# Moved steps, nine gather buffers in the tail, and maxima read back in larger pieces

## The diff under test

- Constants that place work in the steps are changed, among them the loads of sorted blocks (`LOADB`, one step earlier), the sums' store (`SUMS_OUT`, one step before their load), the query and key rows (`ASSEMBLE`), the addition of two groups (`PAIR`), the rotation, the values, the projection, and the last batches' softplus and power.
- The dense experts of batch 14 start at step 530 and not 541 (the projection of batch 15 starts at step 541, before at 538); those of batch 15 start at 560 and not 566. Their weights are loaded 16 steps ahead and not 5.
- From batch 6 on, the gathers of a final use a ring of nine buffers: the three of before and six that lie in `raw`, `sh`, two of `qa` and two of `ka`. For these batches a gather is issued six to eight steps before its addition; before it was two.
- The maxima are laid out in DRAM so that two DMAs of two pieces of 4 KB read a group's rows; before it was four DMAs of pieces of 128 bytes.

```diff
--- before.py
+++ after.py
@@ -30,19 +30,19 @@
 
 QK = ((-23, -22), (-18, -17), (-11, -7), (-5, -1))
 SHUFFLE = (2, 2, 2, 2)
-ROPE = (1, 1, 1, 3, 3)
+ROPE = (1, 1, 1, 2, 2)
 PARTS_OUT = 5
-V = ((10, 12), (15, 17))
+V = ((11, 12), (17, 19))
 XT_LOAD = -41
 X_LOAD = 43
 
-ASSEMBLE = -6
+ASSEMBLE = -4
 M_SPLIT, M_OUT, M_IN = (-1, -1, 2)
 EVAC = 24
-SUMS_OUT, SUMS_IN, RECIP, REC_OUT, REC_IN, SCALE = (2, 2, 5, 5, 6, 8)
-PAIR = 11
-BIASX = 55
-PROJ = ((58, 61), (65, 65))
+SUMS_OUT, SUMS_IN, RECIP, REC_OUT, REC_IN, SCALE = (1, 2, 5, 5, 6, 8)
+PAIR = 9
+BIASX = 56
+PROJ = ((61, 61), (62, 65))
 RESIDUAL = (61, 65)
 VAR1 = 66
 NORM1 = (68, 68)
@@ -53,33 +53,35 @@
 TOP2 = (74, 75)
 RANK = 77
 PLACE = 77
-SCATTER = (78, 79, 80, 81, 82, 83, 84, 85)
-UP = (77, 78)
-GATE = 83
-DOWN = (87, 89)
-BASE_OUT = 93
+SCATTER = (78, 79, 80, 81, 82, 83, 84, 84)
+UP = (76, 77)
+GATE = 85
+DOWN = (87, 87)
+BASE_OUT = 97
 
 EXPS = 76
 SOFTPLUS = (78, 99)
 POW = 104
 
-LAST_EXPS, LAST_SOFTPLUS, LAST_POW = (78, (80, 81), 85)
-
-LOADB, TURNB, UPB, GATEB, DOWNB, STOREB = (-2, 0, 1, 2, 3, 4)
+LAST_EXPS, LAST_SOFTPLUS, LAST_POW = (76, (77, 78), 79)
+
+LOADB, TURNB, UPB, GATEB, DOWNB, STOREB = (-3, 0, 1, 2, 3, 4)
 
 
 
 GROUPS = (6, 6, 2)
-BLOCKS_AT = ((90, 4.0, 25, 250, 4.0), (92, 2.0, 27, 146, 3.0), (92, 1.0, 11, 103, 2.0))
-FINALS_AT = ((278, 13), (158, 5), (125, 6))
+BLOCKS_AT = ((90, 4.0, 25, 252, 4.0), (92, 2.0, 27, 146, 2.0), (92, 1.0, 11, 103, 2.0))
+FINALS_AT = ((278, 13, 6, 356, 13), (158, 5, 6, 300, 5), (126, 5, 2, 156, 6))
 
 
 DENSE = 2
-DENSE_AT = ((93, 1), (86, 1))
-LOADD, GATED, DOWND = (-5, 1, 2)
-WEIGHTS, VAR3, NORM3, OUTD = (0, 24, 25, 27)
-BASE_IN, GATHER, ADD, VAR2, NORM2, OUT = (-1, (1, 2, 2, 4), (3, 4, 5, 6), 6, 8, 9)
-LATE, PREP, PADS = 11, (18, 20, 22, 24), 40
+DENSE_AT = ((82, 1), (80, 1))
+LOADD, GATED, DOWND = (-16, 1, 2)
+WEIGHTS, VAR3, NORM3, OUTD = (-1, 21, 23, 24)
+
+BASE_IN, GATHER, ADD, VAR2, NORM2, OUT = range(6)
+FINAL_STEPS = ((-1, (1, 2, 2, 4), (3, 4, 5, 6), 6, 8, 9), (2, (0, 0, 1, 1), (6, 7, 8, 9), 9, 10, 11))
+LATE, PREP, PADS = (14, (21, 23, 25, 27), 43)
 
 WARM = (5, 6, 4, 4, 5)
 NG = 3
@@ -98,8 +100,11 @@
 JMAX, TMAX = max(NBLOCKS), 2 * max(GROUPS)
 BLOCK_OF = {32 * LAST_OF[g] + (at + int(j * per) if j < n else at2 + int((j - n) * per2)): FIRST_BLOCK[g] + j
             for g, (at, per, n, at2, per2) in enumerate(BLOCKS_AT) for j in range(NBLOCKS[g])}
-FINAL_OF = {32 * LAST_OF[g] + at + int(k * per): LAST_OF[g] + 1 - GROUPS[g] + k
-            for g, (at, per) in enumerate(FINALS_AT) for k in range(GROUPS[g])}
+FINAL_OF = {32 * LAST_OF[g] + (at + int(k * per) if k < n else at2 + int((k - n) * per2)): LAST_OF[g] + 1 - GROUPS[g] + k
+            for g, (at, per, n, at2, per2) in enumerate(FINALS_AT) for k in range(GROUPS[g])}
+
+NGG, NGL = 3, 9
+FIRST_LATE = 4 * GROUPS[0]
 DENSE_OF = {32 * (SPARSE + k) + at + x * per: E * k + x for k, (at, per) in enumerate(DENSE_AT) for x in range(E)}
 
 
@@ -143,9 +148,22 @@
     return BLOCK_OF.get(s - at, -1)
 
 
-def final_due(s, at):
-
-    return FINAL_OF.get(s - at, -1)
+def final_due(s, step, t=0):
+
+    for kind, steps in enumerate(FINAL_STEPS):
+        at = steps[step][t] if step in (GATHER, ADD) else steps[step]
+        b = FINAL_OF.get(s - at, -1)
+        if b >= 0 and (b >= GROUPS[0]) == (kind == 1):
+            return b
+    return -1
+
+
+def gathered(k):
+
+    if k < FIRST_LATE:
+        return k % NGG, k // NGG + 1
+    i, n = (k - FIRST_LATE) % NGL, (k - FIRST_LATE) // NGL + 1
+    return i, n + (len(range(i, FIRST_LATE, NGG)) if i < NGG else 0)
 
 
 def dense_due(s, at):
@@ -228,7 +246,7 @@
     slp = sb("slp", [128, 7, H])
     slc = sb("slc", [128, 1])
     negm = sb("negm", [128, 2, 4, 4])
-    mp = sb("mp", [128, 2, 4, 2, 4])
+    mp = sb("mp", [128, 2, 2, 2, 2, 4])
     mT = sb("mT", [128, 2, 32])
     lgT = sb("lgT", [128, 128])
     pvs = sb("pvs", [128, 6, T])
@@ -278,7 +296,7 @@
 
     bd = sb("bd", [128, E])
     comb = sb("comb", [128, 2, DENSE, 4, E])
-    gg = [sb(f"gg{i}", [128, 2, C]) for i in range(3)]
+    gg = [sb(f"gg{i}", [128, 2, C]) for i in range(NGG)]
     bs = [sb(f"bs{i}", [128, 4, C]) for i in range(2)]
 
     pS = ps("pS", [128, 2, T])
@@ -288,7 +306,7 @@
 
     d_part = [dr(f"d_part{i}", [2, H, D, 2, T], F32) for i in range(2)]
     d_bias = [dr("d_qbias", [2 * NBOUND, H, T], F32), dr("d_kbias", [2 * NBOUND + 2, H, T], F32)]
-    d_m = dr("d_m", [2, 4, 4, 2, 4, 32], F32)
+    d_m = dr("d_m", [2, 4, 2, 4, 4, 32], F32)
     d_sum = [dr(f"d_sum{i}", [4, T], F32) for i in range(2)]
 
 
@@ -304,6 +322,8 @@
     bias2 = [yb[0][0:E + 1, 0, :], yb[0][0:E + 1, 1, :], yb[1][0:E + 1, 0, :]]
 
     raw_q, sh_q = (gg[i][:, :, :].rearrange("p k c -> p (k c)") for i in range(2))
+    ggl = [x[:, :, :] for x in gg] + [x[:, :].rearrange("p (k c) -> p k c", k=2) for x in (raw, sh)]
+    ggl += [x[0][:, i, :].rearrange("p (k c) -> p k c", k=2) for x in (qa, ka) for i in range(2)]
     parts_q = bs[0][:, :, :].rearrange("p (k t) c -> p k (t c)", k=2)
     hot = ee[:, 1, 0, 0:H]
     bpos = ee[:, 0, 0:4, :].rearrange("p a t -> p (a t)")[:, 0:30 * 64].rearrange("p (r e) -> p r e", e=64)
@@ -327,7 +347,7 @@
     out_w = [sem(f"out_w{i}") for i in range(2)]
     y_w = [sem(f"y_w{i}") for i in range(3)]
     bs_in = [sem(f"bs_in{i}") for i in range(2)]
-    gg_in = [sem(f"gg_in{i}") for i in range(3)]
+    gg_in = [sem(f"gg_in{i}") for i in range(NGL)]
     xg_in = [sem(f"xg_in{i}") for i in range(NX)]
     wb_in = [sem(f"wb_in{i}") for i in range(4)]
     qk_in = [sem(f"qk_in{i}") for i in range(4)]
@@ -449,15 +469,14 @@
 
         def m_out(g):
             e.wait_ge(s_mT, g + 1)
-            e.dma_start(d_m[g % 2].rearrange("a h p t i -> (a h p t) i"), mT[:, g % 2, :]).then_inc(m_w[g % 2], 16)
+            e.dma_start(d_m[g % 2].rearrange("r a t k i -> k (r a t) i"), mT[:, g % 2, :]).then_inc(m_w[g % 2], 16)
 
         def m_rows_in(g):
             i = g % 2
             e.wait_ge(m_w[i], 16 * (g // 2 + 1))
-            for j in range(4):
-                r0 = 64 * (j % 2) + 62
-                e.dma_start(qa[g % 4][r0:r0 + 2, j // 2, :].rearrange("p (t a i) -> p t a i", t=4, a=4),
-                            d_m[i][:, j].rearrange("a p t i -> p t a i")).then_inc(m_in[i], 16)
+            for c in range(2):
+                e.dma_start(qa[g % 4][64 * c + 62:64 * c + 64, :, :],
+                            d_m[i][2 * c:2 * c + 2].rearrange("p a t k i -> p (a t k i)")).then_inc(m_in[i], 16)
 
         def sums_out(g):
             e.wait_ge(s_ev, g + 1)
@@ -652,7 +671,7 @@
 
         def turned_wait(d):
             g = d // 8
-            e.wait_ge(m_in[g % 2], 64 * (g // 2 + 1))
+            e.wait_ge(m_in[g % 2], 32 * (g // 2 + 1))
 
         def turned_rows(d, k):
             if d > 0:
@@ -937,13 +956,14 @@
         def m_split(g):
             i = g % 2
             e.wait_ge(s_max, 16 * g + 16)
-            link(e.tensor_copy(mp[:, i, :, 0, :].bitcast(F32R), negm[:, i, :, :]))
-            linked()
-            link(e.tensor_tensor(mp[:, i, :, 1, :].bitcast(F32R), negm[:, i, :, :], mp[:, i, :, 0, :], ALU.subtract))
+            n_ = negm[:, i, :, :].rearrange("p (a c) t -> p c a t", c=2)
+            link(e.tensor_copy(mp[:, i, :, 0, :, :].bitcast(F32R), n_))
+            linked()
+            link(e.tensor_tensor(mp[:, i, :, 1, :, :].bitcast(F32R), n_, mp[:, i, :, 0, :, :], ALU.subtract))
             linked()
             if g > 1:
                 e.wait_ge(m_w[i], 16 * (g // 2))
-            e.transpose(mT[:, i, :], mp[:, i, :, :, :].rearrange("p h a t -> p (h a t)")).then_inc(s_mT, 1)
+            e.transpose(mT[:, i, :], mp[:, i, :, :, :, :].rearrange("p c r a t -> p (c r a t)")).then_inc(s_mT, 1)
 
         def reciprocals(g):
             e.wait_ge(sum_in[g % 2], 16 * (g // 2 + 1))
@@ -1188,10 +1208,11 @@
             if t == 0:
                 e.wait_ge(s_act, GROUP_OF[b] + 1)
                 e.wait_ge(bs_in[b % 2], 16 * (b // 2 + 1))
-            e.wait_ge(gg_in[k % 3], 32 * (k // 3 + 1))
-            link(e.scalar_tensor_tensor(x_, gg[k % 3][:, 0, :], wts[:, b, 0, t:t + 1], x_, ALU.mult, ALU.add))
-            linked()
-            e.scalar_tensor_tensor(x_, gg[k % 3][:, 1, :], wts[:, b, 1, t:t + 1], x_, ALU.mult, ALU.add).then_inc(s_add, 1)
+            i, n = gathered(k)
+            e.wait_ge(gg_in[i], 32 * n)
+            link(e.scalar_tensor_tensor(x_, ggl[i][:, 0, :], wts[:, b, 0, t:t + 1], x_, ALU.mult, ALU.add))
+            linked()
+            e.scalar_tensor_tensor(x_, ggl[i][:, 1, :], wts[:, b, 1, t:t + 1], x_, ALU.mult, ALU.add).then_inc(s_add, 1)
             e.wait_ge(s_add, k + 1)
             link(e.bn_stats(st[:, 1, t, :], x_))
 
@@ -1328,7 +1349,7 @@
             if (b := due(s, GATE)) >= 0:
                 gate(b)
             for t in range(4):
-                if (b := final_due(s, ADD[t])) >= 0:
+                if (b := final_due(s, ADD, t)) >= 0:
                     add_experts(b, t)
```

(18 more changed lines are left out.)

## The program it belongs to

```python
q, k, v = split(x @ qkv_w.T)                # 16 heads of 16; q and k are then rotated (RoPE)
attn = (q @ k.T) * SCALE + alibi            # alibi: min(j - i, 0) * slope[h] * 8, no causal mask
out  = softmax(attn) @ v
x = layernorm(x + out @ proj_w.T + proj_b)
shared = silu(x @ sW1 + sb1) @ sW2 + sb2
act = sqrt(softplus(x @ routing_W.T + expert_bias))   # 8 experts, each token takes its best two
y[e] = silu(x @ rW1[e] + rb1[e]) @ rW2[e] + rb2[e]
x = layernorm(x + shared + sum over the two best of act[e] * y[e])
```

## Baseline

| | |
|---|---|
| time, median of 3 runs | 1664.29 us (1664.18 to 1665.5) |
| the profiled execution's own time | 1663.59 us |
| its span | 1661.8 us |
| TensorE busy (PE) | 1458.4 us (88%) |
| VectorE busy (DVE) | 1171.7 us (71%) |
| ScalarE busy (ACT) | 1019.3 us (61%) |
| GpSimd busy (POOL) | 723.9 us (44%) |
| chain that ended last | PE 51%, DVE 15%, SPq 14%, DMA 10%, issue 6% |

### Its profile

How to read it: one execution, slowest core, us unless ns; L and a number is a source line. 1 busy time by engine, 2 the same in 40 slices (tenths; PEclk the granted TensorE clock), 3 DMA queues, 4 the chain that set the end, 5 groups by cost and what they waited for, 6 DMA issues and landing times.

```text
span 1661.8 us, 33130 instructions
## 1 busy us (share of the span) xinstructions
PE 1458.4 (88%) x11110; PEld 801.2 (48%) x11110; DVE 1171.7 (71%) x2631; ACT 1019.3 (61%) x1742; POOL 723.9 (44%) x655
## 2 busy tenths in 40 slices
PE   7987999999999889899999899988888999896467
PEld 4433444444444435555555544454455555564345
DVE  7665777878778787666666677857776577645674
ACT  1465666666767656666677576666566587675242
POOL 2233353635545343541535253533666344255630
PEclk8789899999999989999999999999999899998789
DMA  7334243434343324454545433443566566686531
GB/s 208 115 109 147 91 124 101 129 108 132 102 123 116 115 92 141 132 175 139 178 138 165 130 120 116 128 139 120 166 214 222 177 217 209 192 257 212 168 106 51
DMA packets 185349, 242.00 MB, mean 146 GB/s; under 512 B 67239, under 2 KB 104190, under 8 KB 185182
## 3 DMA queue, kind: packets, MB, share of 16 engines
q1 hardware_dynamic: 154746, 181.18, 36.4%
q0 software_dynamic: 10752, 29.37, 5.4%
q10 hardware_dynamic: 19684, 29.33, 5.0%
HBM read 152.53 MB, written 91.44 MB: 147 GB/s over the span
## 4 chain that ended last, share of the span: by engine, by line
PE 51%; DVE 15%; SPq 14%; DMA 10%; issue 6%; POOL 2%; ACT 2%; POOLq 0%; ACTq 0%; DVEq 0%
PE pS L641 15%; PE pV L683 9%; PE pG L707 6%; DVE negm L932 5%; PE pG L729 3%; PE pG L716 3%; SPq L390 2%; DMA xg<-d_x 2%; PE pS L647 2%; DMA d_rec<-scr 2%; PE pG L810 2%; SPq L459 2%; PE pG L818 2%; SPq L499 1%; DMA d_sum<-pvs 1%
## 5 line engine op out<-in xcount | busy, mean ns | idle before, releaser
L932 DVE TENSOR_REDUCE negm<-pS 128x1 f32<-128x512 f32 x1024 | 659.6, 683 | 336.4 <-PE pS L647 329.6
L1368 ACT ACTIVATE ee<-pT,slp 128x512 f32<-128x512 f32 x1024 | 649.0, 684 | 216.8 <-PE pT L668 215.2
L641 PE MATMUL pS<-ka,qa 62*128 62x512 f32 x1024 | 485.4, 509 | 81.0 <-DVE negm L932 68.3
L662 PE MATMUL pT<-qa,ka 64*128 64x512 f32 x1024 | 480.9, 504 | 0.2 <-ACT ee L1368 0.2
L641 PEld LDWEIGHTS pS<-ka,qa 62*128 62x128 f32 x1024 | 198.4, 194 | 330.0 <-issue 312.8
L683 PE MATMUL pV<-ee,vv 128*32 128x512 f32 (+1 forms) x2048 | 286.8, 633 | 0.0
L647 PE MATMUL pS<-mAB,tri 64*128 64x64 bf16 x2048 | 243.6, 200 | 0.0
L668 PE MATMUL pT<-mAB,tri 64*128 64x64 bf16 x2048 | 239.9, 198 | 0.0
L1555 POOL TENSOR_TENSOR raw<-raw,rope 128x512 f32<-128x512 f32 x61 | 78.2, 1282 | 330.0 <-DVE sh L966 329.9
L662 PEld LDWEIGHTS pT<-qa,ka 64*128 64x128 f32 x1024 | 195.6, 191 | 4.5 <-issue 3.1
L647 PEld LDWEIGHTS pS<-mAB,tri 64*128 64x128 bf16 x2048 | 119.8, 99 | 139.6 <-issue 107.3
(11 more groups left out here) (186 smaller groups left out, 2192.8 us busy)
## 6 DMA issues: line engine op xcount, KB each, us to landing
d_part<-parts SPq DMA_DIRECT2D x63, 512.0 KB, 2.8
qa<-d_part SPq DMA_DIRECT2D x378, 64.0 KB
wb<-in_wb SPq DMA_DIRECT2D x77, 256.5 KB
xg<-d_x SPq DMA_DIRECT2D x77, 256.0 KB, 2.9
d_y<-yb ACTq DMA_DIRECT2D x77, 256.0 KB, 2.6
ka<-d_part SPq DMA_DIRECT2D x128, 128.0 KB
xT<-in_xT SPq DMA_DIRECT2D x16, 512.0 KB
ka<-d_part SPq DMA_DIRECT2D x128, 64.0 KB
```

Source lines behind the costliest of these rows:

```text
L641: e.matmul(pS[:, k, :], qa[g % 4][r, i, t * 128:t * 128 + 128].bitcast(F32R), ka[g % 4][r, i, :].bitcast(F32R), start=True, stop=False)
L662: e.matmul(pT[:, k, :], ka[g % 4][r, i, kt * 128:kt * 128 + 128].bitcast(F32R), qa[g % 4][r, i, :].bitcast(F32R), start=True, stop=False)
L932: e.tensor_reduce(negm[:, g % 2, j, t + k:t + k + 1], pS[:, k, :], AX, ALU.max, negate=True).then_inc(s_max, 1)
L1368: e.activation(ee[:, k, d % 7, :], pT[:, k, :], ACT.Exp, scale=slp[:, 6, h:h + 1]).then_inc(s_exp, 1)
```

## Timing with the edit

The edit saved 4.7% of the run time.

The changed kernel takes 1584.41 us, median of 4 runs (1581.88 to 1586.73), against 1664.24 us before; the ratio is 0.9532, with a 95% interval of 0.9493 to 0.957. That is about 80 us faster. The forecast was 1622 us.

The account below looks back on a forecast made before the run. TensorE was taken to set the pace to the end of attention, then VectorE's and GpSimd's queue order. From 1664 us, 30 for the tail and 12 for the body gave 1622, 8 times in 10 between 1600 and 1648.

Parts of the forecast that it names:

- 30 us for the tail: Tail, behind the last row maximum: earlier projection and a shorter way to batch 15's experts give about 30 us.
- Together 12 us: Body: fewer TensorE waits for sorted blocks (37.7 us) and row maxima (68.3 us) give 12 us.
- a third: Body: block loads one step earlier take away about a third of TensorE's 37.7 us of waits for sorted blocks.
- falls only slightly: Body: TensorE's 68.3 us of waits for row maxima fall slightly, from two loads less per group and no store wait.
- The projection near 1542, 17 us earlier: Tail: batch 15's projection starts near 1542 us, before at 1559.2, as gathers no longer block GpSimd.
- 35 us: Tail: from last sums scaled by 1522.6 us to GpSimd's pair addition at 1557.8; not counted whole.
- VectorE now meets some of those experts' gates before the last scaling: Tail: batch 14's experts' gates come ahead on VectorE, so the projection gains 17 us, not the whole 35.
- Without those ... I estimate 45: Tail, projection to batch 15's experts: 45 us, before 58, without batch 14's additions and with gathers landed ahead.
- What follows stays at 45 us: Tail's end, behind the start of batch 15's experts: experts, norm and store stay at 45 us.
- The way to the other side: Body: late query and key rows cost 1 us in each of 64 groups, 1686 us; slower by over 0.2%: chance 0.07.

## Looking back

### Why the prediction was wrong

The forecast was 1622 us with a range of 1600 to 1648; 1584.41 us was measured. The direction was right. Both terms of the sum were mis-sized, in opposite directions: 12 us for the body, the stretch from the first to the last row maximum, which gave 69.3, and 30 us for the tail behind it, which gave 12.9.

**The main cause.** Most of the gain, 69.3 of the 81.7 us between the two spans, comes before the last row maximum, and the larger part of that from SyncE's queue, which was late: TensorE's waits for sorted blocks, which this queue loads, fell from 37.7 to 3.4 us, and SyncE's issuing fell from 14% to 5% of the chain that ended last. Undoing three changes to this queue in the changed kernel (block loads one step earlier, the sums' store one step before their load, the maxima by two loads and not four) brought it back to 1646.15 us, 57 us by the ratios; making these three alone in the kernel before gave 41.5 us (1624.92 us, a ratio of 0.9738, interval 0.9703 to 0.9774), 37.5 of them in the body by the trace. A fourth change acts on the same queue: with the query and key rows assembled at the old step, ahead of the block loads, the changed kernel took 1599.43 us, a ratio to the kernel before of 0.9656 in place of 0.9532, and its body was 9.9 us longer.

**"Together 12 us" for the body.** This term failed, by a factor of almost six. Three things were missing in it. First, the forecast took "a third" of the waits for blocks (37.7 us) to go; in the changed kernel 3.4 us are left. One change alone does little for them: an earlier load step alone left 25.3 of the 38.7 us of the whole run, the two larger loads of maxima alone 37.5, these two and the earlier sums' store together 12.8. Second, a wait of TensorE was counted at its own length. In the trace before, after 2.29 us of waiting for a block, the granted clock fell from 1.00 to below 0.6, and a score matmul took 0.79 us, not 0.49; in batch 9 alone this is 4.2 us of busy time for the same 723 matmuls. Over the body, 45 us of idle time and 24 us of busy time went. Third, the forecast let SyncE's relief (two loads less per group, no wait for the sums' store) act only on the waits for row maxima, which "falls only slightly". Those did, from 68.3 to 63.7 us. But the four loads of maxima held SyncE for 2.6 us in each of 64 groups, which the forecast did not add up: 167 us of issue time became 45. In the kernel before, with two larger loads and nothing else, that gave 21.7 us, while TensorE's waits for blocks stayed at 37.5 us; by which way is not shown beyond this, that most of what the body lost there was busy time of TensorE, 11.8 of 13.8 us.

**The rest of the body.** Some of the gain is not SyncE's queue. In batches 3 to 6, which have no blocks, a batch took 75.0 to 75.9 us before and 74.9 to 75.6 us with the three queue changes alone, but 73.1 to 73.9 us in the changed kernel, and 73.2 to 74.7 us when the three are undone in it. With the rows assembled at the old step they stay at 73.2 to 73.7 us, so it is not that step. Something among the other moved steps (values, rotation, projection, pair, down) gives about 1.7 us a batch. Which of them was not tried and stays open.

**"The projection near 1542, 17 us earlier."** This step failed too: counted from the last row maximum, the projection of the last batch starts 6.8 us later (116.0 us, before 109.2), not earlier. The chain that ends the last batch's attention runs over three engines: VectorE scales the last sums, GpSimd adds a pair of groups, TensorE projects. The step went wrong already in the reading of this chain in the trace before. The forecast saw 35 us to be had, from the last sums scaled "by 1522.6 us" to GpSimd's addition of the pair at 1557.8. But the scaling that ends at 1522.6 us is the last but one of 64. The last, which the pair needs as well, started at 1544.21 and ended at 1547.06, so the pair stood behind gathers in GpSimd's in-order queue for 10.7 us, not 35. Nine buffers did shorten that, to 4.8 us (1484.2 to 1489.0). But the last scaling itself came later, 103.0 us behind the last row maximum where it had been 97.1: in VectorE's in-order queue batch 14's experts, which wait for matmuls, now stand ahead of it. The last sums were inverted 11.0 us after the issue of their load (1456.27 to 1467.26), before 2.4 us (1530.54 to 1532.96). So the pair was added at 107.8 us in both kernels. TensorE in turn reached the projection only behind those experts, 6.9 us after the pair was added. The forecast named the meeting on VectorE ("VectorE now meets some of those experts' gates before the last scaling"), but set it against 35 us that were not there, and did not name the one on TensorE. With the tail of before put back in the changed kernel, the last scaling ended at 94.7 us and the projection started at 100.7.

**"Without those ... I estimate 45"**, for the way from the projection to that batch's experts, 58 us before, was right in direction and too careful. The row at 1617.2 us that the forecast counted to is the second of these experts; counted to the third in both kernels, the way took 61.2 us and takes 38.4, 22.8 less where the forecast had 13. **"What follows stays at 45 us"** held roughly: from the third expert to the end it was 41.4 us and is 44.6. Together the tail gives 6.8 - 22.8 + 3.2 = -12.8 us. With the old tail put back in the changed kernel the time was 1592.96 us, 0.0074 of the time before or 12 us more, which agrees.

**The way to the other side**, query and key rows landing too late, exists but did not decide: these waits were 8.8 us before, are 6.7 us in the changed kernel, and 15.1 us when the queue is made late again. With an early queue the later assembly is a gain; with a late one it was not tried by itself.

### What to carry to other kernels

Read the queue that issues DMAs like any other engine: list what it issues between a task's step and the task's issue, and see how much of its waiting is for its own round trips (here 236 us when it was late, 123 when it was early) and how much for the engines (80 and 152 us for VectorE). Read both beside the waits of the engine that needs the loads: with two larger loads alone SyncE waited 153 us for VectorE, and blocks were still late. In a late queue, a prefetch distance counted in steps is not kept. Changes to it can hang together: the same three were worth 41.5 us in the kernel before and about 57 among the other moved steps. A wait that TensorE loses gives back matmul time at the higher clock too: here 24 us of busy time went with 45 us of idle time. When work is moved into an idle hole ahead of a critical chain, follow that chain through every in-order queue that the moved work also passes. And when a row is taken for the last of its kind, look at all rows of that line and at what the next step waits for: here the last but one was read as the last, and 35 us to be had were 10.7.

### What was not expected of the hardware

- Issuing a load of maxima in two pieces of 4 KB took SyncE a median of 0.303 us, one of 32 pieces of 128 bytes 0.608 us. Both move the same rows in the end (1 MB over the run), so the issue time of these loads followed the pattern and not the bytes.
- A wait of TensorE as short as 2.29 us came with a fall of the clock. In the 8 us from its last part on (770 to 778 us of the kernel before) the granted clock was 0.59 and 0.56, though TensorE was busy in 7.2 of these 8 us; a wait of 1.43 us had ended six microseconds earlier.
- The last scaling of sums on VectorE, in the kernel after a part of the chain that ended last, took 2.85 us before and 3.04 us after, where the median of the 64 is 0.69 and 0.68. In both kernels GpSimd ran its addition of 128x1024 elements beside it (2.35 us from 1544.15, and 2.38 us from 1481.30). Moving that addition was not tried.
